# Sorted edge blocks of 2500 edges in 22 blocks, block sums over 128 destination columns, and layer norms applied on ScalarE, in a four-layer graph network

**Profiler page.** One profiled execution on the slowest core, in us unless ns is written; L12 is line 12 of the kernel. 1 busy time (PEld: TensorE's weight loads), 2 busy tenths in 40 slices (PEclk: granted clock), 3 DMA queues, 4 the chain that ended last, 5 costly groups with the idle time before them and its releaser, 6 DMA issues. The chain is left out here.

```text
span 2881.2 us, 64938 instructions
## 1 busy us (share of the span) xinstructions
PE 2305.4 (80%) x22192; PEld 1676.7 (58%) x22192; DVE 1899.8 (66%) x3810; ACT 1408.4 (49%) x2659; POOL 1937.9 (67%) x1608
## 2 busy tenths in 40 slices
PE   3677776775956777777787788788996999999998
PEld 2466666662433555555555556434545877878786
DVE  7999999993356777777777777401115655656564
ACT  0489889891037777777777777100003222222221
POOL 2287878814229888888887885377712878878875
PEclk7699999997977999999988999899996999999998
DMA  6266667768611111111111112997891222222223
GB/s 68 96 178 192 191 191 192 193 183 207 156 57 50 47 43 45 43 43 45 42 46 40 46 42 16 192 220 169 179 195 49 56 56 56 56 56 62 57 49 64
DMA packets 220459, 285.63 MB, mean 99 GB/s; under 512 B 130299, under 2 KB 166530, under 8 KB 217015
## 3 DMA queue, kind: packets, MB, share of 16 engines
q1 hardware_dynamic: 171548, 246.53, 34.7%
q0 software_dynamic: 48720, 36.84, 6.4%
HBM read 171.50 MB, written 112.09 MB: 98 GB/s over the span
## 5 line engine op out<-in xcount | busy, mean ns | idle before, releaser
L389 POOL DMA_INDIRECT scratch_slots<-sort_pay,sort_slot x400 | 589.2, 1473 | 184.1 <-issue 183.2
L1864 POOL TENSOR_TENSOR score<-score,rise 125x500 f32<-125x500 f32 (+1 forms) x609 | 671.8, 1138 | 42.9 <-DVE peaks L1800 38.9
L2399 POOL DMA_INDIRECT gathered_rows<-scratch_projected,src_i x425 | 518.7, 1221 | 151.1 <-issue 128.9
L1800 DVE CUSTOM_DVE_ANT_0 score<-raw,log_in 125x500 f32<-125x500 f32 (+1 forms) x609 | 353.8, 618 | 160.7 <-PE raw L1685 85.7
L1747 ACT ACTIVATE rise<-raw 125x1000 f32<-125x1000 f32 (+1 forms) x350 | 312.9, 918 | 175.6 <-DVE peaks L1800 91.4
L1700 PE MATMUL probsT<-ident,score 125*125 125x125 f32 x2175 | 355.8, 293 | 29.8 <-ACT score L1756 13.9
L1700 PEld LDWEIGHTS probsT<-ident,score 125*125 125x125 f32 x2175 | 296.5, 199 | 107.7 <-DVE weighed L1821 66.3
L874 PE MATMUL built<-pair_weight,hot 125*128 125x125 bf16 x3750 | 243.4, 226 | 89.5 <-DVE pair_weight L819 88.3
L874 PEld LDWEIGHTS built<-pair_weight,hot 125*128 125x128 bf16 x3750 | 222.0, 102 | 106.9 <-DVE pair_weight L819 106.1
L1685 PE MATMUL raw<-QT,key 32*125 32x500 f32 (+1 forms) x1400 | 201.7, 647 | 93.7 <-DVE peaks L1800 90.6
L1821 DVE COPY weighed<-probsT 125x500 f32<-125x500 f32 x400 | 250.8, 671 | 13.5 <-PE probsT L1700 13.5
(11 more groups left out here) (309 smaller groups left out, 4415.7 us busy)
## 6 DMA issues: line engine op xcount, KB each, us to landing
weights_in<-scratch_weightsT SPq DMA_DIRECT2D x50, 1093.8 KB
scratch_weightsT<-wT SPq DMA_DIRECT2D x25, 1367.2 KB
scratch_logs<-log SPq DMA_DIRECT2D x75, 437.5 KB
log_in<-scratch_logs SPq DMA_DIRECT2D x150, 218.8 KB
counts_in<-scratch_counts SPq DMA_DIRECT2D x25, 683.6 KB
scratch_counts<-cc SPq DMA_DIRECT2D x24, 683.6 KB
gathered_rows<-scratch_projected,src_i POOLq DMA_INDIRECT x425, 3.4
scratch_slots<-sort_pay,sort_slot POOLq DMA_INDIRECT x400
```

The lines of the kernel that those rows point to most:

```text
L389: nc.gpsimd.indirect_dma_start(rows, bass.IndirectOffsetOnAxis(ap=sort["slot"][:, b, c:c + 1], axis=0), pay[:, c, :], None).then_inc(sort[ ...
L1800: nc.vector.tensor_tensor_reduce(out=score[u][h][:, at:at + w], in0=raw[:, h, 0:w], in1=log_in[:, at:at + w], scale=1.0, scalar=-3e38, op0 ...
L1864: nc.gpsimd.tensor_tensor(score[u][h][:, at:at + w], score[u][h][:, at:at + w], rise[:, b, h, 0:w], ALU.add).then_inc(added, 1)
L2399: nc.gpsimd.indirect_dma_start(gathered[:, g % GATHERS, k, :], None, projected, bass.IndirectOffsetOnAxis(ap=src_i[:, FIRST + g, k:k + 1], ...
```

**Starting point.**

| What | Value |
|---|---|
| time, median of 3 runs | 2876.98 us (2876.83 to 2897.43) |
| the profiled execution: its own time, its span | 2882.98 us, 2881.2 us |
| PE, DVE, ACT, POOL busy, share of the span | 80%, 66%, 49%, 67% |
| edge layer's main loop | about 2213 to 2868.7 us |
| PE busy in 2232 to 2808 us, eight stretches of 72 us | 67.54 to 72.00 us each |
| granted clock in these stretches | 0.95 to 1.00 |
| messages (VectorE) waiting for gathered rows, whole loop | 55.8 us |
| placements in the weighted layers, 1780 to 2175 us: 160, busy and idle before them | 188.9 us, 75.0 us |
| DVE's subtraction and cut of one norm (line 152), 25 tiles | 5.1 us |
| last norm, first statistics to last copy of the transposed rows | 2168.6 to 2186.7 us |
| edge layer's preparation, up to the last table part | about 2187 to 2213 us |
| addition of the bias to X in it (line 2302) | 3.49 us |

**Computes.**

```python
h = jnp.maximum(_layernorm(x, axis=-1), 0.0)
x = x + _L0_gnn_ref(h, edge_index, L0_gnn_W, L0_gnn_b)
...
h = jnp.maximum(_layernorm(x, axis=-1), 0.0)
# the last layer, 128 inputs, 128 outputs, 16 features an edge
xw = h @ W
ew = edge_attr @ edge_w
msg = xw[src] * ew
out = jax.ops.segment_sum(msg, dst, num_segments=x.shape[0]) + b
x = x + out
```

**Change tried.** Blocks have 2500 edges, 28 lists and up to 128 slots a list; there are 22 blocks (55,000 edges) and 77 items. A round takes four lists, so that a block has 7 rounds and the loop 154. The sums by destination go over 128 columns. The four lists' slots stand in two pairs, in rows 0 to 35 and 64 to 99, and the attribute product is two matmuls of 256 columns over 36 rows each, where it was one of 512 columns over 72 rows. Blocks are placed in pairs ("batches"), 11 of 40 indirect DMAs, 5 of them in the weighted layers. Norms are `relu(x * rstd + lift)` on ScalarE. In the edge layer the bias is added to the accumulator by GpSimd in place of `X` by VectorE, the table's rounding is pipelined over two steps, and first loads and three gathers are issued in the block ahead of the loop.

```diff
-SORT_BLOCKS = 10
-COLS = 40
+BATCHES = 11
+PER_BATCH = 2
+SORT_BLOCKS = BATCHES * PER_BATCH
+COLS = 20
 BLOCK_EDGES = P * COLS
 SORTED = SORT_BLOCKS * BLOCK_EDGES
-LISTS = 26
+LISTS = 28
-SLOT_ROWS = 2 * FULL
-REACH = 168
+REACH = 128
+SECOND_ROWS = 64
+SLOT_ROWS_TURNED = SECOND_ROWS + 2 * SLOT
...
-        for t in range(a, b):
-            nc.vector.tensor_scalar(H[:, t, :], X[:, t, :], mv[:, t, 0:1], 0.0, ALU.subtract, ALU.max)
         dve.wait_ge(std_ready, s + 1)
-        nc.vector.reciprocal(rstd[:, a:b], rstd[:, a:b]).then_inc(inv_ready, 1)
+        link(nc.vector.reciprocal(rstd[:, a:b], rstd[:, a:b]))
+        nc.vector.scalar_tensor_tensor(lift[:, a:b], mv[:, a:b, 0], -1.0, rstd[:, a:b], ALU.mult, ALU.mult).then_inc(inv_ready, 1)
...
-                    ins = nc.scalar.activation(H[:, t, :], H[:, t, :], ACT.Copy, scale=rstd[:, t:t + 1])
+                    ins = nc.scalar.activation(H[:, t, :], X[:, t, :], ACT.Relu, bias=lift[:, t:t + 1], scale=rstd[:, t:t + 1])
...
-            place_blocks(nc, T, pool, sort, slots, PLACED_EARLY, SORT_BLOCKS)
+            place_batches(nc, T, pool, sort, slots, PLACED_EARLY, BATCHES)
...
-    PER_BLOCK = LISTS // 2
+    PER_BLOCK = LISTS // QUAD
+    BLOCK_BUFFERS = 4
+    HEAD_CHUNKS = 3
     ROUNDS = SORT_BLOCKS * PER_BLOCK
-    QROWS = QUAD * SLOT
+    QROWS = SLOT_ROWS_TURNED
...
+                pool.wait_ge(last["in"], 16 * LAST_LOADS)
+                pool.wait_ge(emptied, 1)
+                nc.gpsimd.tensor_scalar(acc[:], acc[:], last["bias"][:, 0:1], None, ALU.add)
+                pool.wait_ge(stored, 32)
+                for k in range(HEAD_CHUNKS):
+                    gather_chunk(0, k)
...
-                nc.vector.tensor_tensor(X[:], X[:], bias[:].unsqueeze(1).broadcast_to([P, TILES, D]), ALU.add)
...
+                take_rounded(0)
+                for r in range(len(fours)):
+                    if r + 1 < len(fours):
+                        take_rounded(r + 1)
+                    keep_last_part(r)
...
-            mixed_ps = e(nc.psum_tensor(unique("mixed_ps"), [FULL, 512], F32))
+            mixed_ps = e(nc.psum_tensor(unique("mixed_ps"), [FULL, 2, 512], F32))
-            flat = e(nc.psum_tensor(unique("attr_flipped"), [ROWS16, 512], F32))
+            flat = tr_ps[0:ROWS16, FULL:FULL + P]
...
-                    nc.tensor.matmul(mixed_ps[:], pay_t[:, r % 2, :], quad_mix[:].rearrange("r c d -> r (c d)"), start=True,
-                                     stop=True).then_inc(s_mixed, 1)
+                    for half in range(2):
+                        rows = slice(half * SECOND_ROWS, half * SECOND_ROWS + 2 * SLOT)
+                        ins = nc.tensor.matmul(mixed_ps[:, half, 0:2 * D], pay_t[rows, r % 2, :],
+                                               quad_mix[rows].rearrange("r c d -> r (c d)"), start=True, stop=True)
+                    ins.then_inc(s_mixed, 1)
...
+                    if r == -1:
+                        turn_attributes(0)
+                    if g is not None and g + 1 < ITEMS:
+                        turn_attributes(g + 1)
                     if here(r - 1):
                         sum_block(r - 1)
-                    if r == -1:
-                        turn_attributes(0)
                     if g is not None:
                         factors(g)
-                        if g + 1 < ITEMS:
-                            turn_attributes(g + 1)
```

More of the change, by code:

```diff
@@ L352, in _ @@
             sp.dma_start(table[ROWS:ROWS + GROWS, :], pad[:]).then_inc(table_done, 16)
-            with nc.allow_non_contiguous_dma(reason="runs of forty edges, and one destination of every block"):
+            with nc.allow_non_contiguous_dma(reason="runs of twenty edges, and one destination of every block"):
                 sp.dma_start(sort["base_i"][:], T["dst"][0:SORTED].rearrange("(o b r) -> o b r", o=1, r=BLOCK_EDGES)[:, :, 0]
@@ L388, in place_block, with place_batches @@
-    for c in range(COLS):
-        nc.gpsimd.indirect_dma_start(rows, bass.IndirectOffsetOnAxis(ap=sort["slot"][:, b, c:c + 1], axis=0), pay[:, c, :],
+        fetch_batch(nc, T, sort, b + 1)
+    rows = slots.rearrange("b r s w -> (b r s) w")
+    slot = of_batch(sort["slot"])
+    for c in range(PER_BATCH * COLS):
+        nc.gpsimd.indirect_dma_start(rows, bass.IndirectOffsetOnAxis(ap=slot[:, c:c + 1], axis=0), pay[:, c, :],
                                      None).then_inc(sort["placed"][u], 16)
-def place_blocks(nc, T, pool, sort, slots, first, end):
-    nc.gpsimd.dma_start(sort["raw"][:], attribute_block(T, first)).then_inc(sort["raw_in"], 16)
+def place_batches(nc, T, pool, sort, slots, first, end):
+    fetch_batch(nc, T, sort, first)
@@ L483, in edge_slots @@
         small = lambda name: e(nc.sbuf_tensor(unique(name), [P, SORT_BLOCKS, COLS], F32))
-        sort_src, sort_lo, sort_hi, sort_dst, rank, deep, slot_block = [
-            small(n) for n in ("sort_src", "sort_lo", "sort_hi", "sort_dst", "rank", "deep", "slot_block")]
+        sort_src, sort_hi, sort_dst, rank, slot_block = [
+            small(n) for n in ("sort_src", "sort_hi", "sort_dst", "rank", "slot_block")]
         slot_block_i = e(nc.sbuf_tensor(unique("slot_block_i"), [P, SORT_BLOCKS, COLS], I32))
@@ L654, in list_offsets @@
                 for c in range(COLS):
-                    ins = nc.tensor.matmul(offset_ps[:], above16[:], in_list[:, :, :, c].rearrange("p b s -> p (b s)"),
-                                           start=(c == 0), stop=(c == COLS - 1))
+                    for u in range(2):
+                        ins = nc.tensor.matmul(offset_ps[:, u, 0:BATCHES * LISTS], above16[:],
+                                               in_list[:, BATCHES * u:BATCHES * (u + 1), :, c].rearrange("p b s -> p (b s)"),
+                                               start=(c == 0), stop=(c == COLS - 1))
                 ins.then_inc(offset_done, 1)
@@ L1289, in regular_gcn_layer @@
         last = e(nc.psum_tensor(unique("last_bank"), [P, 512], F32))
[L1290 to L1300, removed]
+        loaded = [sem(f"loaded{u}") for u in range(BUFS)]
+        used = sem("used")
+        scaled_done = sem("scaled_done")
+        bias_done = sem("bias_done")
+        agg_moved = sem("agg_moved")
+        inv_done = sem("inv_done")
+        root_ready = sem("root_ready")
+        root_done = sem("root_done")
+        lin_done = sem("lin_done")
+        sync_go = sem("sync_go")
+        lin_added = sem("lin_added")
         slot_buffers(nc, e, sort)
@@ L1525, in fetch_last_layer @@
         sp.dma_start(last["base_i"][:], T["dst"].rearrange("(o g r) -> o g r", o=1, r=EG * P)[:, :, 0]).then_inc(last["in"], 16)
+        sp.dma_start(last["bias"][:], T["L3_gnn_b"].rearrange("(d o) -> d o", o=1)).then_inc(last["in"], 16)
         for name, out in (("src", last["src_i"]), ("dst", last["dst_i"])):
@@ L1529, in fetch_last_layer @@
         sp.dma_start(last["mix"][k * EDIM:(k + 1) * EDIM, k, :], T["L3_gnn_edge_w"]).then_inc(last["in"], 16)
-    for k in range(4):
-        sp.dma_start(last["quad_mix"][k * SLOT:k * SLOT + EDIM, k, :], T["L3_gnn_edge_w"]).then_inc(last["in"], 16)
-LAST_LOADS = 3 + EG + 4
+    for half in range(2):
+        for k in range(2):
+            at = half * SECOND_ROWS + k * SLOT
+            sp.dma_start(last["quad_mix"][at:at + EDIM, k, :], T["L3_gnn_edge_w"]).then_inc(last["in"], 16)
+LAST_LOADS = 3 + EG + 4 + 1
 def attention(nc, T, logs, keysT, X, H, QT, V, ident, last):
@@ L2086, in _, with general_edges @@
                             multiply_output(G - 1)
-def general_edges(nc, T, src_i, dst_i, dst_rel, attr, attrT, mix, index, gathered, message, acc, ident,
+def general_edges(nc, T, src_i, dst_i, dst_rel, attr, attrT, mix, index, gathered, message, acc, bias, ident,
                   iota, iota_tile, projected):
@@ L2172, in _ @@
                     dve.wait_ge(reduced, EGROUPS + 1)
-                    nc.vector.tensor_copy(acc[:, bass.ds(t * P, P)], sums[:])
+                    nc.vector.tensor_scalar(acc[:, bass.ds(t * P, P)], sums[:], bias[:, 0:1], None, ALU.add)
             clear_semaphores(nc, (attr_loaded, prepared, started, arrived, turned, kept, factored, made, reduced,
@@ L2210, in edge_layer, with load_block, load_attributes, gather_chunk @@
         span_all_i = e(nc.sbuf_tensor(unique("span_all_i"), [FULL, REACH], I32))
+        slots_in = [e(nc.semaphore(unique(f"slots_in{u}"))) for u in range(BLOCK_BUFFERS)]
+        attr_loaded = [e(nc.semaphore(unique(f"attr_loaded{u}"))) for u in range(ATTRS)]
+        attributes = T["edge_attr_16"].rearrange("(g p c) k -> g p (c k)", p=P, c=EG)
+        def load_block(sp, b):
+            u = b % BLOCK_BUFFERS
+            by_half = slots[b].rearrange("r (j l x) w -> r j l (x w)", l=2, x=2)
+            for half in range(2):
+                at = half * SECOND_ROWS
+                sp.dma_start(pay[:, u, :, at:at + 2 * SLOT], by_half[:, :, half, :]).then_inc(slots_in[u], 16)
+        def load_attributes(sp, g):
```

(57 more changed lines are left out.)

168 lines of the change are left out of this document (95 added, 73 removed).

**Effect.** Run time went down by 2.3%.

The kernel with the change takes 2821.15 us (median of 10 runs, 2815.75 to 2832.19), the kernel before 2886.21 us in the same comparison (10 runs, 2876.83 to 2904.4). The ratio is 0.9771, with a 95% interval of 0.9745 to 0.9797: 65 us, or 2.3%, faster.

The account below looks back on a forecast made before the run. GpSimd's gathers and TensorE were taken as almost level in the edge loop, with TensorE alone setting it after the change. Savings of 20 + 8 + 9 - 12 = 25 us gave 2850 us, range 2815 to 2880.

Parts of the forecast that it names:

- the two engines of the loop: Edge layer's main loop: GpSimd and TensorE almost level; with 385 gathers, about 581 us, GpSimd leaves the limit to TensorE alone.
- which part of the change acts: Most of the change acts in the edge layer's main loop, 655 us, where gathers fall from 425 to 385.
- TensorE's steps: Edge layer's loop: 154 rounds at 2.85 us and 77 items at 2.4 us give 625 us, plus some 20.
- 20 us for the loop: Edge layer's main loop falls from 655 to 635 us, 645 less a third of the possible overlap gain.
- the halves of the array: Edge layer's loop: overlapping attribute matmul halves save up to 0.2 us a round (30 us); a third is taken.
- The strongest way to a slower kernel: Edge layer's loop: switching between halves and whole array keeps rounds at 3.1 us; loop 30 us longer, time 2900 us.
- the preparation, 8 us: Ahead of the edge layer's loop: pipelined rounding, no 3.5 us bias addition and earlier loads give 8 us.
- The norms, 9 us less: Three later norms lose 2 us each, the first about 5, partly eaten by larger one-hots of 22 blocks.
- the fifth batch of placements, 12 us: Second-layer stage (weighted layers): a fifth batch of placements, 66 us, makes the stage end about 12 us later.
- a sum of 25 us: Whole kernel: loop 20, preparation 8 and norms 9 us less, fifth batch 12 us more, 25 us less together.

**Why the time fell by 65 us, and what the prediction had right and wrong.**

**The main cause.** The edge layer's loop became 51 us shorter (649.8 to 598.5 us). GpSimd's indirect gathers had set its pace: 425 of them, 1.51 us each, make 641 us. They became 385, and TensorE's work did not grow with the 24 added rounds (595 us before, 588 after), as each round became cheaper, 2.69 us in place of 3.11. Taking one gather in five out of the kernel before, and nothing else, shortened its loop from 649.8 to 603.9 us, while cutting TensorE's block sums from 168 to 128 columns there, and nothing else, left the time as it was (ratio 0.9989, 0.9962 to 1.0016). With fewer gathers the cheaper rounds do count: putting the attribute product back over the whole array made the loop after 18.6 us longer, and with rounds of 3.11 us it would have needed about 651 us of TensorE, an estimate.

**The second cause.** The attention, whose code did not change, became 37 us shorter (923.4 to 886.0 us): 24 fewer VectorE instructions ahead of it moved its loop in the program, and each of its jumps back cost 2.7 in place of 5.0 us of idle time. Putting 24 small instructions in front of it again brought the attention to 919.8 us and cost 28 us in all (2848.79 us); the new norms with the loop at this place, put into the kernel before, gave 39 us (2847.43 us), 41 of them in the attention. Against both stand 24 us more in the weighted layers.

**Right: the two engines of the loop, and which part of the change acts.** The prediction said that GpSimd and TensorE were almost level and that fewer gathers would leave TensorE as the limit. After the change TensorE is busy for 71.5 to 71.8 of 72 us in steady windows, at a granted clock of 1.00, and waits 4.0 us in all for messages. But it is the limit by a hair and not by far: for two rounds and an item it takes 7.64 us, and GpSimd's five gathers 7.55.

**Mis-sized: TensorE's steps, and with them 20 us for the loop.** The prediction put the loop after at 635 us, from 154 rounds of 2.85 us, 77 items of 2.4 us and 20 us of filling and waits, with 10 us off for the halves of the array. It took 600.7 us by the prediction's own cut, behind the last part of the table, and 598.5 from the first one-hot on. Its rounds are 2.69 us, which is 25 us less, 10 of them already put down to the halves; its items are 2.26 us, 11 us less; and 12 us are left beside the steps where 20 had been added. The sizes came from the 655 us of the loop before, with 41 us taken off for idle time: 130 rounds of 3.15 us and 85 items of 2.4 us make 614 us. With one gather in five taken out they are 3.11 and 2.24 us at a granted clock of 1.00, 595 us in all, so 60 of the 655 us had been waits, filling and lower clock (0.95 to 0.98 in most windows before), not 41: an engine that waits in many short gaps looks busy, and a part of its gaps was taken for work.

**Mis-sized: the halves of the array, a third of 0.2 us a round.** Ten microseconds had been put down for it. Putting the product back over the whole array made the loop 18.6 us longer, and the kernel took 2837.34 us. The product itself gained 0.27 us a round, and 0.09 us of it went into a later start. The strongest way to a slower kernel, that changing between halves and whole array would eat the saved columns, did not come about.

**Too large: the preparation, 8 us.** From the last norm's end to the loop's first one-hot of sources it went from 32.2 to 27.6 us, 4.6 us shorter; the 6.3 us in the list of stages hold 1.7 us of the norm. The building of the source table, for which the pipelined rounding and the missing bias addition were meant, took 25.6 us in place of 26.4; the other 3.8 us lie between its last part and the first one-hot.

**The norms, 9 us less: right for two of them, wrong for the first.** The three later ones had been given 2 us each. The second, from its first statistics to the attention's first read, went from 44.1 to 42.3 us, and the last from 18.1 to 16.4 us; the third gained nothing that shows (22.8 and 22.9 us to the first matmul of the weighted layers). The first had been given about 5 us, of which the larger one-hots would eat a part. With the new norms alone in the kernel before, the stretch from the first norm to the second was 729.0 us against 730.0, so it brought 1 us at most. With the whole change this stretch took 737.2 us, and 735.1 to 737.7 us in three variants: it became 7 us longer. Of these, 2.6 us had come by the first weights of the adjacency stage, behind the place where the one-hots of 22 blocks are built; where the others arise is open. That the missing instructions would move the attention's loop was not foreseen.

**Half the size, and in part the wrong mechanism: the fifth batch of placements, 12 us, by ending last.** The stage became 24 us longer. In the profile of the kernel after the last placement starts at 2152.85 us, 9.8 us ahead of the stage's end, so it did not end last there; in two variants with five batches it did, and held the next norm up by 3 and 5 us. Leaving the batch out took 7.5 us off (352.9 against 360.4 us), all in the second half of the stage, 162.8 us against 171.5, where the weights arrived more slowly with it. The other part, a first half of 188.5 against 172.8 us, was there in all four traces with the new placing (185.0 to 189.7 us) and in none of the four with the old one (172.8 to 175.2 us), the new norms' own among them; its cause was not found.

So the forecast time, 2850 us, was right in direction, and its range, from 2815 us, just held the 2821.15 us, but by a sum of 25 us whose largest term was less than half of the true one and in which the second cause was missing. That the range held is in part luck, as the errors went both ways: loop and attention together gave 68 us more than forecast, and weighted layers, norms and preparation 30 us less.

**What to carry to other kernels.**

When two engines stand level in a loop, take the engine's undisturbed step from a stretch without waits, not the loop's time divided by its steps. Ask which of the two has a fixed price a step, here one gather every 1.51 us, and lighten both: cutting TensorE's work alone brought nothing here, and moving edges from gathers to rounds at a round's old price would, by the estimate above, have brought nothing either. When a stage changed that the diff does not touch, compare its code's place: look for "issue" at the first instruction behind the jump back of a loop, and try the kernel with a few small instructions ahead. Such a gain or loss (28 to 39 us here) belongs to no part of an algorithm and can turn round with the next edit.

**What the runs showed of the hardware.**

- A loop's jump back cost VectorE 4.7 to 5.4 us of idle time a pass with the attention's loop at instruction 856 of its program and 2.6 to 2.9 us at 832; the body has 330 instructions. The stage changed by more than these 2.3 us for each of its ten jumps, 23 us. TensorE has less to do there, and its clock is lower there: in the window from 1060 to 1072 us it was busy for 6.8 us at a granted clock of 0.72 before, and for 9.1 us at 0.75 after; in another pass the clock fell to 0.84 and 0.88 in two windows in a row before, and to 0.87 and 0.99 after. How much of the stage's 37 us is clock was not measured. The Trainium skill's page "Runtime: NRT & Kernel Launch", section "Instruction fetch mechanics", says that instructions are fetched in blocks of 256 and that a taken branch to one outside the two blocks held makes the engine wait for a fetch. That VectorE idles at the jump in each pass would agree with it, but no run here shows a fetch; what makes it 5.0 us at one place and 2.7 us at the other stays open.
- GpSimd's indirect gathers of 125 rows, one after another, were 1.20 us busy and 0.30 us apart, 1.51 us each, over the 640 us of the loop before.
- Two float32 matmuls of 36 rows and 256 columns in rows 0 to 35 and 64 to 99 of the array took 0.64 us, where one of 100 rows and 512 columns took 0.91 us and one of 72 rows 0.92 us; the pair started 0.09 us later.
- Held by the gathers, TensorE was granted 0.91 to 0.95 of its clock in five windows of the loop before with block sums over 128 columns; with one gather in five gone, or after the change, it was 1.00, which is the 2.4 GHz level throughout.
